# FFN2 as seven block products on two groups of 1024 tokens, with block sums of W2 made by GpSimd

### Which function is being tuned?

```python
x = x + attn(layernorm(x), W_qkv, W_out)      # causal attention; x is [2048, 1024] on each core
h = relu(layernorm(x) @ w1 + b1)              # w1 [1024, 4096]
x = x + h @ w2 + b2                           # w2 [4096, 1024]: FFN2
```

### Which lines change?

FFN2 is written as the seven products of Strassen's method (in Winograd's form) on 2x2 blocks. The groups are now two, of 1024 tokens. The 1024 tokens of a group are cut into two halves, the 4096 widths into two halves and the 1024 output columns into two halves; h becomes four quarters a, b, c, d, and W2 four blocks B11, B12, B21, B22. Each of the seven phases multiplies one quarter of h, or a sum of quarters (S1 to S4, made by VectorE in place, or in a buffer e), by one block of W2 or a sum T1 to T4. A phase is 16 x 4 products of 128x128 by 512 columns. FFN2 then has 2 x 7 x 64 = 896 products.

The sums T1 to T4 are made during attention by GpSimd, with 4 subtractions of 128x512 bfloat16 for each of 16 row pairs, and stored with the bfloat16 W2 in DRAM. In the feed-forward part W2 has no fixed place in SBUF: each phase loads its block, 2 MB in four quarters of 512 KB, into one buffer, each quarter as soon as the phase before has done with it. A phase's results are added to x by VectorE; some phases go on accumulating in the same PSUM banks. FFN1 now uses each w1 tile for 1024 tokens, and ScalarE takes the relu of one 512-token half while VectorE takes the other.

```diff
-NG = S // TF
+NG = 2
+GC = TC // NG
...
+PHASES = ("B11", "B21", "T2", "T3", "T1", "T4", "B22")
...
-    w2b_d = nc.dram_tensor("w2b", [128, 24 * D], BF16, kind="Internal")
+    w2b_d = nc.dram_tensor("w2b", [128, NWW * D], BF16, kind="Internal")
+    w2t_d = nc.dram_tensor("w2t", [128, 4 * 16 * 512], BF16, kind="Internal")
...
-        w2hi_sb = sb("w2hi_sb", [128, 16, D], BF16)
-        h1_sb = sb("h1_sb", [128, NWW, TF], BF16)
-        lnf2_sb = sb("lnf2_sb", [128, 2, DC, TF], BF16)
+        w2r_sb = sb("w2r_sb", [128, 16, 512], BF16)
+        qe_sb = sb("qe_sb", [128, 16, 512], BF16)
+        hb_sb = sb("hb_sb", [128, 2, 16, 512], BF16)
+        lnf2_sb = sb("lnf2_sb", [128, DC, 1024], BF16)
...
+        def quarter(name, off, n):
+            buf, base = {"a": (lnf_sb, 0), "c": (lnf_sb, 8192), "b": (hb_sb, 0),
+                         "d": (hb_sb, 8192), "e": (qe_sb, 0)}[name]
+            pitch = 8192 if name == "e" else 16384
+            return AP(buf, base + off, [[pitch, 128], [1, n]])
+        def h_ap(ww, th):
+            return quarter(("a", "c", "b", "d")[2 * (ww // 16) + th], ww % 16 * 512, 512)
...
+            def block_store(s):
+                e.wait_ge(pool_tc, s + 1)
                 e.dma_start(
-                    AP(lnf_sb, (2 * i + 1) * D, [[16 * D, 128], [1, D]]),
-                    AP(w2b_d, i * D, [[24 * D, 128], [1, D]]),
-                ).then_inc(w2s_in[i // 4], 16)
+                    AP(w2t_d, s * 2048, [[4 * 8192, 128], [1, 2048]]),
+                    tout_sb[:, :, :],
+                ).then_inc(t_out, 16)
+                e.wait_ge(t_out, 16 * (s + 1))
+                e.dma_start(
+                    AP(w2b_d, s * D, [[NWW * D, 128], [16 * D, 2], [1, D]]),
+                    (bin1_sb if s % 2 else bin0_sb)[:, :, :],
+                ).then_inc(b_out, 16)
+                e.wait_ge(b_out, 16 * (s + 1))
+            def w2_load(n):
+                p, q = n % 28 // 4, n % 4
+                if n >= 4:
+                    done, last = divmod(n - 4, 4)
+                    if last < 3:
+                        e.wait_ge(pe_w2, 3 * done + last + 1)
+                    else:
+                        e.wait_ge(pe_f2, 4 * done + 4)
+                what = PHASES[p]
+                if what[0] == "T":
+                    src = AP(w2t_d, (int(what[1]) - 1) * 512 + q * 8192,
+                             [[4 * 8192, 128], [2048, 4], [1, 512]])
+                else:
+                    src = AP(w2b_d, (16 * (what[1] == "2") + 4 * q) * D + 512 * (what[2] == "2"),
+                             [[NWW * D, 128], [D, 4], [1, 512]])
+                e.dma_start(
+                    AP(w2r_sb, q * 2048, [[8192, 128], [512, 4], [1, 512]]), src
+                ).then_inc(w2_in[q], 16)
...
+            for s in range(16):
+                block_store(s)
             e.wait_ge(pe_pv, NSTEP)
-            for i in range(4):
-                e.dma_start(
-                    w2hi_sb[:, 4 * i:4 * i + 4, :],
-                    AP(w2b_d, (8 + 4 * i) * D, [[24 * D, 128], [D, 4], [1, D]]),
-                ).then_inc(w2s_in[2 + i // 2], 16)
-            for g in range(NG):
-                for i in range(8 * g, min(8 * g + 8, 8 * NG - 1)):
-                    e.wait_ge(dve_y, i + 1)
-                    e.dma_start(
-                        AP(y_d, (i // 2) * 128 * D + 512 * (i % 2), [[D, 128], [1, 512]]),
-                        x_sb[:, i // 2, 512 * (i % 2):512 * (i % 2) + 512],
-                    ).then_inc(y_out, 16)
+            for n in range(28 * NG):
+                w2_load(n)
...
-            def w2_cast(i, r=0, rows=128):
-                ww = 2 * i + 1 if i < 8 else 8 + i
+            def w2_cast(s, hi, r=0, rows=128):
+                if s >= 2 and hi == 0 and r == 0:
+                    e.wait_ge(b_out, 16 * (s - 1))
                 e.dma_start(
-                    AP(w2b_d, (r * 24 + i) * D, [[24 * D, rows], [1, D]]),
-                    AP(w2_d, (ww * 128 + r) * D, [[D, rows], [1, D]]),
-                ).then_inc(w2_scr, 16)
+                    (bin1_sb if s % 2 else bin0_sb)[r:r + rows, hi, :],
+                    AP(w2_d, ((16 * hi + s) * 128 + r) * D, [[D, rows], [1, D]]),
+                ).then_inc(t_in[s % 2], 16)
+            def t_ops(s):
+                blk = bin1_sb if s % 2 else bin0_sb
+                b11, b12, b21, b22 = (blk[:, hi, col:col + 512] for hi in range(2) for col in (0, 512))
+                if s > 0:
+                    e.wait_ge(t_out, 16 * s)
+                e.wait_ge(t_in[s % 2], 32 + 64 * (s // 2))
+                e.tensor_sub(tout_sb[:, 0, :], b12, b11)
+                e.tensor_sub(tout_sb[:, 2, :], b22, b12)
+                e.drain()
+                e.tensor_sub(tout_sb[:, 1, :], b22, tout_sb[:, 0, :])
+                e.drain()
+                e.tensor_sub(tout_sb[:, 3, :], b21, tout_sb[:, 1, :]).then_inc(pool_tc)
...
+            for k in range(52):
                 e.wait_ge(pe_s, BLOCK_STEP[k])
                 for i in range(8 * (NPAIR - 3)):
                     if 5 * i // 6 == k:
                         wqk_piece(i)
-                if k < 32:
-                    w2_cast(8 + k // 2, 64 * (k % 2), 64)
-            e.wait_ge(pe_s, BLOCK_STEP[34])
+                for s in TBLOCK.get(k, ()):
+                    t_ops(s)
+                for h in range(56):
+                    if w2_block(h) == k:
+                        w2_cast(2 + h // 4, h % 4 // 2, 64 * (h % 2), 64)
+                for n, used, block in W1FIRST:
+                    if block == k:
+                        e.wait_ge(pe_f, used)
+                        w1_load(n)
...
+            def f2_matmul(mm_bank, what, ww, i, col, cols, start, stop):
+                return e.matmul(
+                    bankap(mm_bank, cols), quarter(what, ww * 512 + 128 * i, 128),
+                    AP(w2r_sb, ww * 512 + col, [[8192, 128], [1, cols]]),
+                    start=start, stop=stop, skip_group_check=True)
             for g in range(NG):
-                e.wait_ge(act_lnf, TC + 4 * g + 3)
-                for ww in range(4 if g == 0 else 0, NWW):
-                    n = NWW * g + ww
+                for n in range(NWW * g + (0 if g else 8), NWW * (g + 1)):
+                    if n == NWW:
+                        e.wait_ge(act_lnf, TC + 15)
                     e.wait_ge(w1_in[n % 8], 16 * (n // 8 + 1))
-                    for dc in range(DC):
-                        mm = e.matmul(
-                            bankap(ww % 4, TF),
-                            wstage[:, n % 8, dc * 128:dc * 128 + 128],
-                            lnf2_sb[:, g % 2, dc, :],
-                            start=(dc == 0), stop=(dc == DC - 1), skip_group_check=True)
-                        if dc == 0 and n >= 4:
-                            at(mm, dve_h1, n - 3)
-                    mm.then_inc(pe_f1)
-                    if g + 1 < NG and ww in (16, 18, 20, 22):
-                        t = (ww - 16) // 2
-                        if g == 0 and t == 0:
-                            e.wait_ge(dve_t, 4 * NPAIR)
-                        e.wait_ge(dve_ln, TC + 4 * (g + 1) + t + 1)
-                        if t >= 2:
-                            e.wait_ge(act_lnf, TC + 4 * (g + 1) + t - 2)
-                        transposes(t, 4 + t % 2)
-                for i in range(8 * g, min(8 * g + 8, 8 * NG - 1)):
-                    c2, dh = (i // 2) % 4, i % 2
-                    for ww in range(NWW):
-                        if i == 0 and ww % 8 == 0:
-                            if ww < 16:
-                                e.wait_ge(w2b_in[ww // 8], 16 * 8)
-                            e.wait_ge(w2s_in[ww // 8], 64 if ww < 16 else 32)
-                        if i == 8 * g and ww >= 28:
-                            e.wait_ge(dve_h1, NWW * g + ww + 1)
-                        mm = e.matmul(
-                            bankap(6 + dh), h1_sb[:, ww, 128 * c2:128 * c2 + 128],
-                            w2ap(ww, 512 * dh),
-                            start=(ww == 0), stop=(ww == NWW - 1), skip_group_check=True)
-                        if ww == 0 and i >= 2:
-                            at(mm, dve_y, i - 1)
-                    mm.then_inc(pe_f2)
+                    f1(n, 0)
+                    f1(n, 1)
...
+                for p in range(7):
+                    what = "abaecdb"[p]
+                    base = 0 if p % 2 else 4
+                    if p == 1:
+                        e.wait_ge(act_h, NWW * (g + 1))
+                        e.wait_ge(dve_h1, NWW * (g + 1))
+                    if p == 2:
+                        e.wait_ge(dve_s2, 8 * (g + 1))
+                    if p == 3:
+                        e.wait_ge(dve_s3, 8 * (g + 1))
+                    if p == 4:
+                        e.wait_ge(dve_s1, 8 * (g + 1))
+                    if p == 6:
+                        e.wait_ge(dve_s4, 8 * (g + 1))
+                    if g == NG - 1 and p == 6:
```

(184 more changed lines are left out.)

207 lines of the change are left out of this document (115 added, 92 removed).

### Where does the old version spend its time?

The page is one execution under the profiler, slowest core; times in us unless marked ns, Lnnn a source line. Parts: engine busy times, 40 slices in busy tenths (PEclk is TensorE's granted clock), DMA queues, the critical chain, the costliest instruction groups (busy, mean ns, idle before and its releaser), DMA issues.

```text
span 813.2 us, 21385 instructions; the slowest of 8 cores (809.0 to 813.2 us)
## 1 busy us (share of the span) xinstructions
PE 787.6 (97%) x9403; PEld 412.6 (51%) x9403; DVE 351.3 (43%) x603; ACT 320.0 (39%) x405; POOL 164.2 (20%) x256
## 2 busy tenths in 40 slices
PE   4999999999999998899999999999999999999998
PEld 2455555555655665565544444444445444444445
DVE  5773346556465465647631146411175311244111
ACT  3664699999999999940200000100002000000000
POOL 1031022222222013104551013250032420121000
PEclk9999999999999999999999999999999999999999
DMA  8999434442433236589991149951099911498011
GB/s 257 313 148 125 51 39 46 53 45 36 52 43 41 55 43 87 114 193 191 151 142 39 39 79 153 139 97 39 32 131 150 141 39 39 71 150 117 27 39 40
DMA packets 42813, 76.98 MB, mean 95 GB/s; under 512 B 6240, under 2 KB 12640, under 8 KB 42080
## 3 DMA queue, kind: packets, MB, share of 16 engines
q0 software_dynamic: 33072, 49.37, 45.9%
q1 hardware_dynamic: 9648, 26.24, 10.1%
HBM read 116.03 MB, written 14.68 MB: 161 GB/s over the span
## 4 chain that ended last, share of the span: by engine, by line
PE 87%; ACT 5%; issue 3%; DVE 2%; DVEq 1%; DMA 1%; ACTq 0%; POOLq 0%
PE arena L818 26%; PE arena L793 26%; PE arena L565 10%; PE arena L653 7%; PE arena L625 6%; PE arena L520 4%; ACT p_sb L927 4%; PE arenab L489 2%; PE arena L542 2%; ACT lntm_sb L927 1%; PE arena L829 1%; DMA identb_sb<-identf 1%; PE arena L769 1%; PE arena L674 1%; DVE bst_sb L948 1%
## 5 line engine op out<-in xcount | busy, mean ns | idle before, releaser
L793 PE MATMUL arena<-lnf_sb,wstage 128*128 128x512 bf16 x992 | 216.7, 379 | 0.0
L927 ACT ACTIVATE p_sb<-arena 128x1024 bf16<-128x1024 f32 x192 | 177.4, 1027 | 3.2 <-PE arena L625 3.0
L793 PEld LDWEIGHTS arena<-lnf_sb,wstage 128*128 128x128 bf16 x992 | 96.4, 98 | 114.1
L369 POOL DMA_DIRECT2D wstage<-w x128 | 68.3, 533 | 338.1 <-PE arena L793 265.3
L1125 DVE TENSOR_SCALAR h_sb<-arena,b1c_sb 128x512 bf16<-128x512 f32 x128 | 94.9, 745 | 95.9 <-PE arena L793 93.3
L565 PE MATMUL arena<-lnf_sb,wstage 64*128 64x512 bf16 x896 | 132.3, 376 | 0.9 <-ACT v_all L860 0.7
L818 PE MATMUL arena<-lnf_sb,h_sb 128*128 128x512 bf16 x496 | 112.1, 379 | 0.0
L818 PE MATMUL arena<-w2hi_sb,h_sb 128*128 128x512 bf16 x496 | 112.1, 379 | 0.0
L625 PE MATMUL arena<-qpair,kpair 64*128 64x512 bf16 (+3 forms) x640 | 107.8, 349 | 4.2 <-ACT lntm_sb L927 1.7
L1139 DVE TENSOR_TENSOR x_sb<-arena,x_sb 128x512 f32<-128x512 f32 x31 | 21.4, 692 | 192.4 <-PE arena L818 192.4
L840 ACT ACTIVATE rsd_sb<-bag_sb,cst_sb 128x1 f32<-128x1 f32 (+2 forms) x21 | 6.2, 294 | 199.3 <-DVE bag_sb L951 194.4
(11 more groups left out here) (69 smaller groups left out, 559.9 us busy)
## 6 DMA issues: line engine op xcount, KB each, us to landing
wstage<-w POOLq DMA_DIRECT2D x128, 256.0 KB, 6.0
x_sb<-x SPq DMA_DIRECT2D x16, 512.0 KB, 20.4
y<-x_sb SPq DMA_DIRECT2D x31, 256.0 KB, 2.0
w2b<-w POOLq DMA_DIRECT2D x32, 128.0 KB, 3.9
w2hi_sb<-w2b SPq DMA_DIRECT2D x4, 1024.0 KB, 12.0
wstage<-wqk POOLq DMA_DIRECT2D x40, 64.0 KB, 3.6
wf_sb<-wv SPq DMA_DIRECT2D x4, 512.0 KB, 17.0
wout_sb<-wout POOLq DMA_DIRECT2D x4, 512.0 KB, 12.6
```

The source lines that it names most:

```text
L369: e.dma_start(wstage[:, n % 8, :], AP(w1_d, n % NWW * 128 * 1024, [[1024, 128], [1, 1024]]),).then_inc(w1_in[n % 8], 16)
L793: mm = e.matmul(bankap(ww % 4, TF), wstage[:, n % 8, dc * 128:dc * 128 + 128], lnf2_sb[:, g % 2, dc, :], start=(dc == 0), stop=(dc == DC - ...
L927: at(e.activation(p_ap(n, 0, [[512, 2], [1, w]]), AP(arena, 2 * (n % 2) * 512, [[AR, 128], [512, 2], [1, w]]), AF.Exp, scale=0.125), pe_s, ...
```

### How fast was the old version?

| | |
|---|---|
| device time, median of 3 | 813.79 us |
| span of the profiled execution (slowest core, core 4) | 813.2 us |
| spans of the eight cores | 809.0 to 813.2 us |
| granted TensorE clock, core 4 | 0.996 |
| TensorE (PE) busy | 787.6 us, 97% |
| VectorE (DVE) busy | 351.3 us, 43% |
| ScalarE (ACT) busy | 320.0 us, 39% |
| GpSimd (POOL) busy | 164.2 us, 20% |
| chain that ended last | PE 87%, ACT 5%, issue 3%, DVE 2% |

### Did it help?

Slower: a run takes 1.8% more time than it did.

The changed kernel took 829.22 us in the median of five executions, against 813.68 us for the kernel before. Ratio 1.0176, 95% interval [1.0134, 1.0218]. One execution of each, in which one or both dies ran at a lower clock, is left out of that ratio; the other four of the changed kernel took 824.0, 825.0, 829.2 and 831.9 us, a wider spread than the kernel before has (813.1 to 813.8). The forecast was 790 us, with a range of 784 to 801. That the kernel became slower is clear of the noise; whether by more than 2% is not.

A forecast was written before the change was run, and what follows sets the result against it. The prediction took TensorE to bound the feed-forward part, with added work mostly off its path. It summed 813.8 - 27.6 (fewer products) + 4 (disturbed work and longer feed-forward start) = 790 us, range 784 to 801.

The forecast's parts named there:

- Fewer products, 27.6 us: FFN2 on TensorE: 128 fewer products (1024 to 896) of 0.216 us each, all on the path that sets the end.
- VectorE's work between two phases: Feed-forward part: sums into x, S2 sums and group 0 normalizations take 13.1 us, just inside a phase of 13.8 us.
- Reloading W2: FFN2: each 512 KB quarter of W2 has 10.4 us to land and needs about 6 us.
- The other course that the prediction named: FFN2: W2 reloads land 2 us late in each of 14 phases, giving back 28 us: 818 us; no separate chance given.
- GpSimd's 64 subtractions are 75 us of a nearly idle engine: Attention: 64 GpSimd subtractions, each half of 2.35 us, make 75 us on an engine with little else to do.
- 4 us for disturbed work: Estimated addition of 4 us for disturbed VectorE and ScalarE work in attention and a longer start of the feed-forward part.

### Why was the prediction wrong?

**Fewer products, 27.6 us: right in kind, and mostly delivered.** The prediction took 128 products of 0.216 us off the path. From the first FFN1 product to the end, core 4 went from 451.6 to 428.5 us, 23.1 us less, and the eight cores 20.5 to 25.8 us less.

**VectorE's work between two phases: right.** After the first of the seven phases, VectorE's additions to x, eight sums of h quarters and four normalizations were to fit in about 13.1 us, within the 13.8 us of a phase. After, in the timeline of VectorE:

```profile
522.86 2.48 DVE L1341 TENSOR_TENSOR x_sb<-arena,x_sb 128x512 f32<-128x512 f32 x4 [6.78 <-PE arena L906]
525.43 4.91 DVE L1314 TENSOR_TENSOR lnf_sb<-lnf_sb 128x1024 bf16<-128x1024 bf16 x8
530.43 3.54 DVE L1126 TENSOR_SCALAR lntm_sb<-x_sb,bag_sb,rsd_sb 128x1024 bf16<-128x1024 f32 x4
536.67 2.48 DVE L1341 TENSOR_TENSOR x_sb<-arena,x_sb 128x512 f32<-128x512 f32 x4 [2.70 <-PE arena L906]
```

From 522.86 to 533.97 us it takes 11.1 us, and VectorE then waits 2.70 us for the next phase.

**Reloading W2: right but for the last phase.** A quarter of 512 KB was to have 10.4 us and to need about 6; it landed in a median of 4.0 to 5.2 us, and no phase but the last waited. The other course that the prediction named, in which the loads come 2 us late in each of 14 phases (818 us), did not come. The last phase of the second group, however, makes its output tiles one after another, so its first tile asks for all four quarters within 3.45 us and not within 10.4. Core 4, TensorE:

```profile
803.62 1.02 PE L906 MATMUL arena<-w2r_sb,hb_sb 128*128 128x512 bf16 x4 [0.35 <-DMA w2r_sb<-w2b]
806.74 13.11 PE L906 MATMUL arena<-w2r_sb,hb_sb 128*128 128x512 bf16 x67 [2.10 <-DMA w2r_sb<-w2b]
```

It waits 2.5 us (1.7 to 4.1 us on the eight cores), and the granted clock is 0.79 and 0.87 in the two windows of 5 us after 805 us. The wait, and an estimated 1.7 us for the clock (5 x 0.21 + 5 x 0.13), make up most of the 4.5 us that core 4's feed-forward part lacks.

**"GpSimd's 64 subtractions are 75 us of a nearly idle engine", with 4 us for disturbed work: this step failed, and it is the main cause of the outcome.** Their length was well judged (four groups of 16, 18.5 to 18.8 us each, 74.7 us in all). What they do to others was not: the attention part grew by 26 to 36 us on the eight cores, where 4 us were put down. Added alone to the kernel before, the subtractions cost 22 us (836.2 against 813.9 us), and left out of the changed kernel they give back 21 us (807.0 us). While GpSimd's subtractions read SBUF, VectorE's operations with two SBUF inputs stand still: masks of 128x256 went from 0.29 to 0.5 us on average on core 4 of the changed kernel, single ones beyond 2 us, and TensorE's wait for VectorE went from 1.7 to between 9 and 16 us a core. With memsets in their place, GpSimd busy for 61 us without reading, the masks stayed at 0.29 us and the kernel took 821.6 us, so some 14 or more of the 22 us are the blocked masks, and up to 8 come from GpSimd's being busy at all. The engine's idleness was the wrong thing to look at. The right one was the order of attention: TensorE of core 6 of the kernel before was idle for 8.6 of the 267.4 us from 90 us to the first FFN1 product, so a mask that comes 2 us late has nothing to be absorbed by.

**What the prediction left out: GpSimd's queue.** The query and key weights are loaded from the queue in which the loads of W2 rows now wait for DRAM stores. It made TensorE wait up to 15.2 us at one place on one core, with the clock at 0.72 in the 30 us around it. With the store of W2 issued ahead of the subtractions, and these kept, the kernel took 820.5 us, by the ratios some 8 us less (1 to 14 by the intervals); this cost also differs much from core to core.

**What it also left out: late instructions, and the added transfers.** The change writes 10.5 MB more to DRAM (14.68 to 25.17 MB on the page), nearly all of it during attention. With the subtractions left out and the store of W2 issued early the kernel took 802.3 us, and with 15 of 16 stores of T1 to T4 left out as well 799.0 us. Attention then still has 1.6 to 7.9 us of idle TensorE that no engine and no load of data ends, against 0.0 to 1.3 before (5.8 to 12.0 in the changed kernel). The trace shows what does: every such gap of 0.5 us or more ends 0.8 to 1.6 us after a 16 KB packet of the instruction queue has landed, so TensorE stands without instructions. That the added and bunched transfers delay these fetches fits the counts, but the run that took stores away does not settle it (its interval overlaps that of the run before), and what is left of the way to 790 us was not followed up.

From forecast to measurement, in ratios to the kernel before: 0.971 forecast, 0.9810 with neither subtractions nor 15 of the stores and the W2 store early, 0.9846 with all stores, 0.9914 with the W2 store late, 1.0176 with the subtractions. The last step is more than half of the way.

### What carries over to other kernels?

An idle GpSimd is not free help beside a busy VectorE. Ask of each operation that it would run whether it reads SBUF, and which VectorE operations at that time have two SBUF inputs; if TensorE waits for one of them within a microsecond or two, the help costs more than its own length suggests. Keep loads that someone waits for out of a queue in which anything waits for a store, and where a buffer is reloaded in quarters, look for the phase whose loop order wants them all at once; here it was the last. Idle time of a tightly packed engine that no other engine ends should be held against the packets of the instruction queue before it is called unexplained.

### What was not expected of the hardware?

- Two GpSimd subtractions of 1.17 and 1.15 us, one right behind the other, held a mask of 0.29 us for 2.40 us: the blocked operation waited out both. A VectorE operation on 16 columns, 0.175 us long, went to 0.417 us on average, with single ones of up to 2.8 us, so what counts is not how much is read.
- GpSimd memsets of 128x1024 bfloat16 (956 ns each) did not delay the same masks at all (288 ns against 287).
- TensorE's clock fell from 1.00 to 0.76 and 0.51 of its full 2.4 GHz, averaged over 3 and 2 us, right after a single idle gap of 3.0 us, ahead of which it was busy throughout, and single products of 512 columns took 0.61 us there and not 0.38. For 3.4 us the clock stood at the lower of its two levels, 1.2 GHz. A stall in a tight stretch can thus cost more than its length.
- TensorE ran out of instructions: 246 idle gaps of 0.5 us or more in eight kernels, one of them in the kernel before, each ended within 0.8 to 1.6 us of the end of a 16 KB instruction packet.
